# Order and queue of the first loads, and a batch-norm statistics tail taken by halves, in a two-block attention kernel

**Profiler page.** One profiled execution on the slowest core, in us unless ns is written; L12 is line 12 of the kernel. 1 busy time (PEld: TensorE's weight loads), 2 busy tenths in 40 slices (PEclk: granted clock), 3 DMA queues, 4 the chain that ended last, 5 costly groups with the idle time before them and its releaser, 6 DMA issues.

```text
span 411.9 us, 7363 instructions; the slowest of 8 cores (408.9 to 411.9 us)
## 1 busy us (share of the span) xinstructions
PE 393.0 (95%) x2660; PEld 352.7 (86%) x2660; DVE 331.9 (81%) x530; ACT 269.9 (66%) x454; POOL 246.5 (60%) x143
## 2 busy tenths in 40 slices
PE   7677998999999999999999999999999999999996
PEld 5346888988997999899889979999999987888896
DVE  0499989888988999698989978979975258687973
ACT  1676887777678768667886877578866335435551
POOL 0655789787788769776968886678755210012320
PEclk9999999999999999999999999999999999999999
DMA  6849869757854885587478646856664000033442
GB/s 177 298 103 246 239 153 269 190 130 200 219 152 111 248 223 133 123 247 204 111 203 214 180 102 155 207 116 139 169 190 103 0 2 0 2 66 92 101 127 76
DMA packets 49907, 62.03 MB, mean 151 GB/s; under 512 B 5520, under 2 KB 45072, under 8 KB 49424
## 3 DMA queue, kind: packets, MB, share of 16 engines
q1 hardware_dynamic: 48880, 60.78, 56.4%
q10 hardware_dynamic: 992, 0.79, 0.8%
HBM read 19.60 MB, written 1.05 MB: 50 GB/s over the span
## 4 chain that ended last, share of the span: by engine, by line
PE 71%; DVE 18%; DMA 4%; issue 3%; ACT 2%; SPq 0%; POOL 0%; ACTq 0%; DVEq 0%
PE a_ps L368 41%; PE m_ps L368 15%; PE s_ps L368 14%; DVE turned L902 7%; DVE pexp L881 3%; DMA tok<-x_tok_dram 3%; DVE pt_lo L910 2%; DVE neg_max L1100 2%; DMA pt<-turned 1%; PE s_ps L503 1%; DVE kt L868 1%; ACT pexp L810 1%; DVE qs L868 1%; SPq L280 0%; DVE kt L1087 0%
## 5 line engine op out<-in xcount | busy, mean ns | idle before, releaser
L1165 POOL TENSOR_TENSOR pt_lo<-pt,pt_hi 128x1024 fp32r<-128x1024 f32 (+2 forms) x50 | 114.1, 2282 | 91.6 <-ACT pt_hi L682 91.3
L902 DVE STREAM_TRANSPOSE turned<-pexp 128x1024 f32<-128x1024 f32 x71 | 147.1, 2071 | 2.4 <-ACT pexp L810 2.4
L368 PE MATMUL a_ps<-v,pt_hi 128*128 128x256 f32 x752 | 137.6, 283 | 3.7 <-POOL pt_lo L1165 2.9
L368 PEld LDWEIGHTS a_ps<-v,pt_hi 128*128 128x128 f32 x752 | 118.2, 190 | 8.2 <-POOL pt_lo L1165 4.2
L368 PE MATMUL a_ps<-v,pt_lo 128*128 128x256 f32 x376 | 106.2, 282 | 0.0
L732 ACT ACTIVATE pexp<-pexp,neg_max 128x1024 f32<-128x1024 f32 x64 | 73.6, 1150 | 38.5 <-DVE neg_max L886 38.4
L881 DVE CUSTOM_DVE_ANT_0 pexp<-s_ps,fixed 128x1024 f32<-128x1024 f32 x64 | 78.0, 1219 | 15.3 <-PE s_ps L368 15.2
L368 PE MATMUL s_ps<-kt,qs 128*128 128x512 f32 x256 | 76.6, 420 | 2.5 <-DVE row_max L881 1.4
L682 ACT ACTIVATE pt_hi<-pt 128x1024 fp32r<-128x1024 f32 (+4 forms) x57 | 53.3, 946 | 30.9 <-DMA pt<-turned 30.3
L368 PEld LDWEIGHTS a_ps<-v,pt_lo 128*128 128x128 f32 x376 | 71.6, 191 | 0.0
L1165 POOL TENSOR_TENSOR in_lo<-pt,in_hi 128x1024 fp32r<-128x1024 f32 x21 | 50.6, 2408 | 22.4 <-ACT in_hi L682 22.4
(11 more groups left out here) (129 smaller groups left out, 470.0 us busy)
## 6 DMA issues: line engine op xcount, KB each, us to landing
pt<-turned SPq DMA_DIRECT2D x280, 128.0 KB, 2.7
x_raw<-x_dram SPq DMA_DIRECT2D x16, 512.0 KB, 4.8
tok<-x_tok_dram SPq DMA_DIRECT2D x15, 512.0 KB, 6.2
kt<-kt SPq DMA_DIRECT2D x7, 512.0 KB, 5.0
tok<-qkv_w_dram SPq DMA_DIRECT2D x1, 768.0 KB, 5.2
out_dram<-u SPq DMA_DIRECT2D x3, 256.0 KB, 2.1
fixed<-consts_dram SPq DMA_DIRECT2D x1, 576.0 KB, 14.0
fixed<-consts_dram SPq DMA_DIRECT2D x1, 512.0 KB, 12.9
```

The source lines that it names most:

```text
L368: return nc.tensor.matmul(o, a, b, start=start, stop=stop)
L902: nc.vector.transpose(turned_32[:, slot, :, :, :].rearrange("p q a c -> p a q c"), pexp[:, n % 2, :].rearrange("p (a r q) -> p a q r", a=N ...
L1165: nc.gpsimd.tensor_tensor(by_quadrants(pt_lo, layer, n, part), by_chunks(layer, n, part), by_quadrants(pt_hi, layer, n, part).bitcast(F32) ...
```

**Starting point.**

| what | value |
| --- | --- |
| time, median of 3 runs | 415.54 us (414.65 to 456.62) |
| the profiled execution: its own time, and the span of its slowest core | 413.72 us, 411.9 us |
| spans of the 8 cores | 408.9 to 411.9 us, granted clock 0.991 to 1.000 |
| TensorE busy | 393.0 us (95%) |
| VectorE, ScalarE, GpSimd busy | 331.9, 269.9, 246.5 us |
| chain that ended last, by engine | PE 71%, DVE 18%, DMA 4%, issue 3% |

**Computes.**

```python
# block 1: attention with a distance, then batch norm over all 8 images
v = einsum('oc,bcn->bno', Wv, xf); q = einsum('ic,bcn->bni', Wq, xf); k = einsum('ic,bcn->bin', Wk, xf)
relation = softmax(einsum('bni,bim->bnm', q, k) / dist, axis=-1)   # N = 1024, dist 1024 x 1024
y = einsum('bnm,bmo->bno', relation, v)
u = einsum('oc,bchw->bohw', Wu, y)
mean = mean(u, axis=(0, 2, 3)); var = var(u, axis=(0, 2, 3))       # over all 8 images
x = relu((u - mean) * rsqrt(var + eps) * bn_gamma + bn_beta + x)
# block 2: group norm, self-attention, projection, residual
h = group_norm(x, 32 groups); q, k, v = split(qkv_w @ h + qkv_b)
attn = softmax(einsum('bcn,bcm->bnm', q, k) * C ** -0.5)
out = x + proj_w @ einsum('bcm,bnm->bcn', v, attn) + proj_b
```

**Change tried.** The load of the query and key weights and that of the first 128 tokens leave ScalarE's queue for SyncE's. There the order is now: weights, first half of x, first 128 tokens, second half of x, and then the rest as before. In the tail of the batch statistics the last addition to `gram`, the product with the weight, the weighing and the sum to moments each go by halves of 128 rows or columns, with a count of the semaphore for each half. The means go to `s_ps[0]` in place of `m_ps`, and the moments to other columns of `m_ps`. `own_values(1)`, which writes `s_ps[0]`, waits for the mean's copy.

```diff
@@ -285,10 +285,15 @@

         @block.sync
         def _(sp):
-            first = (SIDE - ROWS_PER_TILE) * SIDE
-            for h in range(2):
+            def load_first_x(h):
                 sp.dma_start(x_raw[:, h, :, :].rearrange("p k n -> p (k n)"), x[0, h])\
                     .then_inc(x_loaded[h], 16)
+
+            first = (SIDE - ROWS_PER_TILE) * SIDE
+            sp.dma_start(wqk_raw[:, :, :], by_rows(wqk_t)).then_inc(wqk_loaded, 16)
+            load_first_x(0)
+            sp.dma_start(tok[:, 0, :], x_tok[0, :, 0:C]).then_inc(tok0_loaded, 16)
+            load_first_x(1)
             sp.dma_start(tok[:, 1:NT // 2, :].rearrange("p t c -> p (t c)"),
                          x_tok[0, :, C:NT // 2 * C]).then_inc(tok_loaded[0], 16)
             sp.dma_start(inv_dist[:, first:], consts[:, 2 * P + first:]).then_inc(dist_loaded, 16)
@@ -508,6 +513,8 @@

                 if h == 0:
                     pe.wait_ge(scaled, TILES)
+                else:
+                    pe.wait_ge(bn_step, 1)
                 pe.wait_ge(z_turned_act, (2, 5)[h])
                 pe.wait_ge(z_turned_dve, (2, 3)[h])
                 for o in range(KC):
@@ -518,27 +525,30 @@
                     last.then_inc(own_u, 1)

             def gram_by_weights():
-                pe.wait_ge(gram_added, B)
-                for j in range(KC):
-                    for k in range(KC):
+                for k in range(KC):
+                    pe.wait_ge(gram_added, OWN + k + 1)
+                    for j in range(KC):
                         first = Z_HI + j * P
                         last = mm(a_ps[:, j, 0:C], gram[:, k, first:first + P], w0_whole[:, k, :],
                                   k == 0, k == KC - 1)
-                last.then_inc(gram_times_w, 1)
+                        if k == KC - 1:
+                            last.then_inc(gram_times_w, 1)

                 pe.wait_ge(gram_summed, 2)
+                pe.wait_ge(z_turned_act, 5)
+                pe.wait_ge(z_turned_dve, 3)
                 for o in range(KC):
                     for k in range(KC):
-                        last = mm(m_ps[:, 0, KC + o:KC + o + 1], w0_whole[:, k, rows(o)],
+                        last = mm(s_ps[0][:, 0, KC + o:KC + o + 1], w0_whole[:, k, rows(o)],
                                   z_mean[:, k:k + 1], k == 0, k == KC - 1)
                 last.then_inc(means, 1)

             def batch_moments():

-                pe.wait_ge(gram_weighed, 1)
-                for o in range(KC):
-                    for j in range(KC):
-                        last = mm(m_ps[:, 1, o:o + 1], gram_w[:, j, rows(o)], gram_mean[:, :],
+                for j in range(KC):
+                    pe.wait_ge(gram_weighed, j + 1)
+                    for o in range(KC):
+                        last = mm(m_ps[:, o, 2 * KC:2 * KC + 1], gram_w[:, j, rows(o)], gram_mean[:, :],
                                   j == 0, j == KC - 1)
                 last.then_inc(moments, 1)

@@ -675,8 +685,6 @@

         @block.scalar
         def _(act):
-            act.dma_start(wqk_raw[:, :, :], by_rows(wqk_t)).then_inc(wqk_loaded, 16)
-            act.dma_start(tok[:, 0, :], x_tok[0, :, 0:C]).then_inc(tok0_loaded, 16)

             def copy(o, i):
                 return nc.scalar.activation(o, i, ACT.Copy)
@@ -987,24 +995,29 @@
                 if Z_LAG <= g < TILES + Z_LAG:
                     take_z_lo(g - Z_LAG)

-            add_gram(OWN)
-            dve.wait_ge(gram_added, B)
+            dve.wait_ge(gram_done, NT * B)
+            dve.wait_ge(gram_added, OWN)
+            for k in range(KC):
+                nc.vector.tensor_tensor(gram[:, k, :], gram[:, k, :], m_ps[:, k, 0:GRAM_COLS],
+                                        ALU.add).then_inc(gram_added, 1)
+            dve.wait_ge(gram_added, OWN + KC)
             nc.vector.tensor_tensor(z_sum[:, :], gram[:, :, HI_SUM], gram[:, :, LO_SUM], ALU.add)\
                 .then_inc(gram_summed, 1)
             dve.wait_ge(gram_summed, 1)
             nc.vector.tensor_scalar(z_mean[:, :], z_sum[:, :], 1.0 / COUNT, None, ALU.mult)\
                 .then_inc(gram_summed, 1)
-            dve.wait_ge(gram_times_w, 1)
-            nc.vector.tensor_tensor(gram_w[:, :, :], a_ps[:, :, 0:C], w0_whole[:, :, :], ALU.mult)\
-                .then_inc(gram_weighed, 1)
+            for j in range(KC):
+                dve.wait_ge(gram_times_w, j + 1)
+                nc.vector.tensor_tensor(gram_w[:, j, :], a_ps[:, j, 0:C], w0_whole[:, j, :], ALU.mult)\
+                    .then_inc(gram_weighed, 1)
             dve.wait_ge(means, 1)
-            nc.vector.tensor_copy(bn_mean[:, :], m_ps[:, 0, KC:2 * KC]).then_inc(bn_step, 1)
+            nc.vector.tensor_copy(bn_mean[:, :], s_ps[0][:, 0, KC:2 * KC]).then_inc(bn_step, 1)
             dve.wait_ge(bn_step, 1)
             nc.vector.tensor_tensor(bn_sq[:, :], bn_mean[:, :], bn_mean[:, :], ALU.mult)\
                 .then_inc(bn_var, 1)
             dve.wait_ge(bn_var, 1)
             dve.wait_ge(moments, 1)
-            nc.vector.tensor_tensor(bn_dev[:, :], m_ps[:, 1, 0:KC], bn_sq[:, :], ALU.subtract)\
+            nc.vector.tensor_tensor(bn_dev[:, :], m_ps[:, :, 2 * KC], bn_sq[:, :], ALU.subtract)\
                 .then_inc(bn_var, 1)
             dve.wait_ge(bn_var, 2)
             nc.vector.tensor_scalar(bn_rstd[:, 0, :], bn_dev[:, :], 0.0, EPS, ALU.max, ALU.add)\
```

**Effect.** About level: a run takes 0.38% less time than it did.

| what | before | after |
| --- | --- | --- |
| time, median of 20 runs each | 416.04 us | 414.65 us |
| ratio, 95% interval | | 0.9962 [0.9948, 0.9976] |
| the profiled execution: its own time, span of its slowest core | 413.72, 411.9 us | 414.58, 412.8 us |
| spans of the 8 cores in it | 408.9 to 411.9 us | 408.3 to 412.8 us |

The account below looks back on a forecast made before the run. The prediction took the start to be bounded by TensorE's wait for tokens and the distances' landing, with TensorE, busy 95%, passing the gain on. Start 2.3 us and statistics 0.1 us: 415.5 - 2.3 - 0.1 = 413.1 us, range 410.3 to 415.6 us.

Parts of the forecast that it names:

- the start's term: At the kernel's start: loads in one queue in the new order bring the first scalings forward, taken as 2.3 us.
- TensorE stands 3.12 us for the first 128 tokens, and all of it can go.: At the start: tokens and second half of x land about 3 to 4 us sooner, so TensorE's 3.12 us wait can go.
- The first scaling starts 1.3 to 2.9 us earlier, 2.3 likely.: First block's masked scalings: at most 2.9 us gained at the first, at least 1.3 us at the second; 2.3 us taken.
- The bound by the distances' landing: First masked scaling needs the inverse distances' first part, landed at 15.0 us as before: at most 17.90 - 15.0 = 2.9 us gained.
- its way to end slower: At the start: both parts of the distances land 1 to 3 us later, scaling becomes the wait, about 416.5 us; over 2% slower 0.01.
- TensorE then passes the offset on to the end.: After the first scalings: TensorE, busy 95%, carries the start's gain of 2.3 us through to the kernel's end.
- In the statistics TensorE never waits, so 0 to 0.2 us.: Batch statistics' tail: halves hand over earlier, but TensorE never waits and weighing hides behind the means; 0 to 0.2 us, 0.1 summed.

**Why the prediction held, and where it was wrong.**

The forecast was 413.1 us from 415.5 us, a gain of 2.4 us within a range of 410.3 to 415.6 us; measured were 414.65 us and a ratio of 0.9962 [0.9948, 0.9976], a gain of 1.6 us. The size was near, but not for the reasons given: the start's term was far too large, and by luck it stood in for a gain that the sum did not have. **The main cause of the gain is in the second block, which the prediction left out: 1.0 us of the 1.6.** From the group norm's aggregation to the end it takes 68.95 us instead of 69.95, in one profiled execution of each kernel, and all eight cores of after are shorter than any of before. There one exponential no longer starts 0.3 us late, and VectorE's subtractions no longer wait behind GpSimd's; it came with the two DMA issues taken out of ScalarE's stream. The statistics gave 0.3 us. For the start, put down at 2.3 us, 1.6 - 1.0 - 0.3 = 0.3 us is left, and as the interval lets the whole gain lie between 1.0 and 2.2 us, that is not told from nothing.

- "TensorE stands 3.12 us for the first 128 tokens, and all of it can go." The wait mostly went (0.3 us in the mean of the cores instead of 1.9), but the step behind it failed: that in one queue the tokens *and the second half of x* would land 3 to 4 us sooner. The tokens land 2.4 us sooner (9.0 us in the mean of three executions with the new loads, 11.4 us of four with the old), but the second half of x, which now stands behind weights and tokens in its own queue, lands 1.0 us later (10.8 against 9.8 us), and TensorE waits up to 1.8 us for that instead. With the old loads and TensorE simply taking the second half first, its keys were taken up at 12.5 us; with the new loads at 13.5 us; before at 13.9. The first projection hardly gained either: it needs the weights and the first half of x, the later of which lands at 7.2 us with the old loads and at 7.0 us with the new ones. Also, 3.12 us was the worst core's wait; the eight cores had 0 to 3.1 us.
- "The first scaling starts 1.3 to 2.9 us earlier, 2.3 likely." Measured were 0.6 us in the mean of the cores (16.61 to 16.01 us), 0.15 us with the loads alone; over three executions with each kind of loads it is 0.8 us (17.1 to 16.2 us). The bound by the distances' landing, 15.0 us, was right for the core read (14.95 us) and did not bind there, but in the changed kernel the landing is what the first scaling waited for on one core of eight, and the second scaling on three. Had the scores come sooner, the distances would have been in the way, as the prediction said. That both parts might land 1 to 3 us later, its way to end slower, did not happen: they landed at 14.0 and 17.1 us in the mean of the cores against 13.6 and 16.6 us, and 14.2 and 17.2 us were also seen with the old loads.
- "TensorE then passes the offset on to the end." That step was not refuted: with TensorE taking the second half of x before the tokens' mean, the first scaling started 1.4 us sooner than before and the time fell by 2.1 us (1.2 to 2.9). Of the changed kernel's small gain nothing could be followed. The projection of the fourth image, from where all executions keep nearly the same pace (241 to 243.5 us to the last Gram matmuls), starts at 86.0, 86.9 and 87.9 us in three executions with the old loads and order and at 86.5, 86.7 and 86.3 us in three with the new ones, with cores between 83.7 and 90.6 us. In the mean over cores and runs the loads alone took 0.8 us off the span, the second block's share. What else drains the first microseconds' gain before 86 us was not tested.
- "In the statistics TensorE never waits, so 0 to 0.2 us." It was 0.30 us, on all cores. The chain showed product, means and moments back to back because a wait inside a run of matmuls does not show as a gap there. The weighing was not hidden behind the means: before, it ended 0.06 us ahead of the moments' first matmul. From the first matmul of one to the first of the next, means to moments fell from 0.95 to 0.81 us, once the weighing no longer started only when the whole product was done, and product to means from 1.83 to 1.73 us, which was not explained. The term was 0.1 us and measured 0.3.
- Not in the sum at all: the two DMA issues taken from ScalarE. They shift its instruction stream, and with it the start of one exponential in the second block by 0.3 us. That decides whether VectorE's subtraction starts just ahead of GpSimd's (0.55 us) or just behind it (1.8 us), in up to three tiles in a row, and the block takes 68.95 us instead of 69.95 us. Two tiny copies put into ScalarE's stream brought the late start back on all eight cores and the block to 69.76 us; a wait that lets VectorE always go first took the kernel of before to 68.35 us although the exponential stayed late.

That VectorE's subtraction stands until GpSimd's is done is read from the traces: behind GpSimd's it ends 0.41 to 0.42 us after it, whether it started 0.05 us after it (third tile) or 0.4 us after it (first tile). The Trainium skill, page "SBUF — State Buffer", section "Who interferes with whom", says that a VectorE instruction with two inputs in SBUF and a GpSimd instruction that reads SBUF want the same port pair, which one of them holds to its end: "Issue order, not op shape, decides who blocks". The trace agrees: behind GpSimd, VectorE took 1.92 us instead of 0.55, and behind VectorE, GpSimd took 1.82 us instead of 1.58.

Why ScalarE pauses at that place is open. What was shown is that it goes by the number of instructions ahead in its stream. The traces also hold ScalarE's waits for semaphores, which the timelines leave out, and they show that the pause is not gone in the changed kernel. Where the exponential is late, it starts 0.34 to 0.35 us after the record of the wait ahead of it, and the next wait's record follows 0.05 us later. In the two kernels where it is not late, it starts 0.06 us after that record, and the next one, whose semaphore had been raised 2.5 us before the exponential, comes 0.33 us later. So the pause of 0.3 us has moved behind the start of the exponential, where the 1.1 us of the exponential cover it, on all eight cores. The Trainium skill, page "Runtime: NRT & Kernel Launch", section "Instruction fetch mechanics", says that an engine's instructions are refilled in blocks and that crossing a block's end is "mostly hidden"; a crossing that is not quite hidden would fit the 0.3 us. An 8 KB packet of instructions starts 0.8 to 1.4 us after the pause on every core of all seven kernels, but the trace does not say for which engine, so no run here shows that the pause is such a crossing.

**What to carry to other kernels.**

Taking an instruction from an engine's stream can move the time somewhere far away: compare stretches between fixed points of the program on every core, also where the change has no line, before a gain is put down to the change's purpose. Where VectorE and GpSimd share a piece of work with both inputs in SBUF, do not leave to chance which starts first; one wait that lets the short one go ahead took 1.6 us off the second block, though the time of the whole kernel fell by only 0.17%, with no change inside its interval. When a load holds an engine, look first whether the engine can do the next piece before it: that was worth 2.1 us of the time (1.2 to 2.9), where reordering the loads left about 0.3 us, not told from nothing, since the second half of x, with 256 KB more ahead of it in its queue, landed 1.0 us later.

**What the runs showed of the hardware that was not expected.**

- One ScalarE instruction starts 0.3 us late (1.58 against 1.30 us after the start of the VectorE maximum that it needs), on all 8 cores of five kernels and on none of two, by the number of instructions ahead of it in that engine's stream (571 or 569). In the two the same pause falls behind its start, where it costs nothing.
- A VectorE subtraction of 128x384 that starts 0.05 to 0.2 us after a GpSimd subtraction lasts 1.8 to 1.9 us and ends 0.41 to 0.42 us after it; started ahead of it, 0.55 us.
- Loads at the start are far from even between the cores of one execution: with the same program the first tokens let TensorE go on at 9.1 us on one core and at 12.7 us on another.
